# Attention and FFN layer on eight cores: steps in pairs, K, Q and V units in turn, sooner x and table pieces, zeros multiplied at first, FFN orders shifted

**Profile.** One profiled execution on the slowest core, in us unless ns is written; L12 is line 12 of the kernel. 1 busy time (PEld: TensorE's weight loads), 2 busy tenths in 40 slices (PEclk: granted clock), 3 DMA queues, 4 the chain that ended last, 5 costly groups with the idle time before them and its releaser, 6 DMA issues.

```text
span 632.0 us, 18806 instructions; the slowest of 8 cores (626.6 to 632.0 us)
## 1 busy us (share of the span) xinstructions
PE 586.3 (93%) x6656; PEld 333.2 (53%) x6656; DVE 367.3 (58%) x798; ACT 530.3 (84%) x602; POOL 29.9 (5%) x50
## 2 busy tenths in 40 slices
PE   1879999999999999999999999989998999899984
PEld 0346555666555556665547655545555545555541
DVE  0435455655688888223574275756468544778666
ACT  0325799999999999999977779999999999899964
POOL 5000100000010000000100000011001000010100
PEclk9989999999999999999999999999999999999998
DMA  7999901101331111002300000034002330234507
GB/s 121 174 231 318 248 12 36 24 29 36 68 85 36 34 36 18 2 3 35 51 2 2 2 2 3 2 69 101 36 35 69 54 82 34 60 85 96 133 37 200
DMA packets 12617, 42.67 MB, mean 68 GB/s; under 512 B 1776, under 2 KB 1904, under 8 KB 11632
## 3 DMA queue, kind: packets, MB, share of 16 engines
q0 software_dynamic: 6480, 27.27, 21.7%
q1 hardware_dynamic: 6048, 14.20, 6.6%
HBM read 43.56 MB, written 8.39 MB: 82 GB/s over the span
## 4 chain that ended last, share of the span: by engine, by line
PE 75%; DVE 6%; ACT 6%; DMA 6%; issue 5%; POOL 1%; DVEq 0%; ACTq 0%; POOLq 0%; SPq 0%
PE ps_sc L540 20%; PE ps_j L494 18%; PE ps_pv L569 17%; PE ps_j L504 9%; PE ps_j L523 7%; ACT PT L621 5%; DMA wq<-wqg 3%; DMA tab_s<-tab 2%; PE ps_sc L552 2%; DVE on_s L749 1%; PE ps_j L514 1%; DMA xr<-bfrep 1%; DVE bn L786 1%; DVE bn L787 1%; ACT yqT L602 1%
## 5 line engine op out<-in xcount | busy, mean ns | idle before, releaser
L621 ACT ACTIVATE PT<-ps_sc 128x1024 bf16<-128x1024 f32 x512 | 500.4, 1024 | 54.3 <-PE ps_sc L540 40.7
L569 PEld LDWEIGHTS ps_pv<-va,PT 128*128 128x128 bf16 x4096 | 186.9, 97 | 76.6 <-issue 10.6
L569 PE MATMUL ps_pv<-va,PT 128*128 128x65 bf16 x4096 | 203.6, 193 | 3.9 <-DVE on_s L749 3.3
L540 PE MATMUL ps_sc<-qT,kT 64*128 64x512 bf16 x896 | 174.5, 386 | 6.9 <-ACT PT L621 3.1
L494 PE MATMUL ps_j<-xT,wk 128*128 128x512 bf16 x256 | 78.5, 398 | 15.9 <-DMA xT<-xTc 14.9
L494 PE MATMUL ps_j<-xT,wq 128*128 128x512 bf16 x256 | 81.5, 392 | 0.3 <-DMA wq<-wqg 0.3
L504 PE MATMUL ps_j<-wv,xT 128*128 128x256 bf16 x512 | 74.8, 275 | 0.5 <-DMA wv<-wvg 0.5
L523 PE MATMUL ps_j<-wfq,yqT 128*128 128x512 bf16 x240 | 72.1, 383 | 2.3 <-DVE raw L679 1.2
L540 PEld LDWEIGHTS ps_sc<-qT,kT 64*128 64x128 bf16 x896 | 43.7, 92 | 38.9 <-issue 17.2
L691 DVE TENSOR_TENSOR va<-ps_j,bv_s 128x512 bf16<-128x512 f32 x32 | 22.1, 693 | 60.2 <-PE ps_j L504 42.4
L504 PEld LDWEIGHTS ps_j<-wv,xT 128*128 128x128 bf16 x512 | 41.3, 98 | 28.8 <-issue 25.2
(11 more groups left out here) (66 smaller groups left out, 315.8 us busy)
## 6 DMA issues: line engine op xcount, KB each, us to landing
xr<-x POOLq DMA_DIRECT2D x4, 2048.0 KB, 55.8
xr<-bfrep POOLq DMA_DIRECT2D x16, 512.0 KB, 5.7
out<-zf SPq DMA_DIRECT2D x15, 512.0 KB, 3.1
wst<-wfh SPq DMA_DIRECT2D x16, 256.0 KB, 2.8
xT<-xTc POOLq DMA_DIRECT2D x3, 1024.0 KB, 31.7
wk<-wkg POOLq DMA_DIRECT2D x8, 256.0 KB, 5.4
wq<-wqg POOLq DMA_DIRECT2D x8, 256.0 KB, 9.5
wv<-wvg POOLq DMA_DIRECT2D x4, 512.0 KB, 8.6
```

The costliest lines, as they stand in the source:

```text
L540: i = e.matmul(ps_sc[:, n % 2, half * 512:(half + 1) * 512], kT[r0:r0 + 64, g % 2, hp, kt * 128:(kt + 1) * 128], qT[r0:r0 + 64, q_block(2 ...
L569: i = e.matmul(ps_pv[:, half, t * 65:t * 65 + 65], PT[:, n % 4, half * 512 + t * 128:half * 512 + (t + 1) * 128], va[:, g % 2, kt, h * 65: ...
L621: e.activation(PT[:, n % 4, :], ps_sc[:, n % 2, :], AF.Exp, bias=SHIFT, scale=0.125).then_inc(exp_done, 1)
```

**Starting point.**

| | before |
|---|---|
| median of 3 runs | 633.08 us (632.3 to 633.09) |
| profiled execution | 633.54 us |
| its span (slowest core; others 626.6 to 631.8) | 632.0 us |
| TensorE busy / ScalarE busy / VectorE busy | 586.3 / 530.3 / 367.3 us |
| chain that ended last | PE 75%, DVE 6%, ACT 6%, DMA 6%, issue 5% |
| transfer engines' busy share, 8 to 80 us | 0.96 to 1.09 |
| slice 100 to 300 us: PE, ACT busy | 198.4, 190.8 us of 200 |
| slice 330 to 370 us: PE, ACT busy | 40.0, 29.7 us of 40 |
| slice 400 to 420 us: PE, ACT busy | 17.97, 17.72 us of 20 |
| slice 540 to 560 us: PE, ACT busy | 17.33, 17.82 us of 20 |

**Reference program.**

```python
# x: (8, 2048, 1024); 16 heads of 64
def attn(x):
    xq = (x @ wq_w.T + wq_b).reshape(bs, seq_len, H, HD)     # xk, xv alike
    xq = _apply_rope(xq, cos, sin)                           # xk alike
    scores = jnp.einsum('bhqd,bhkd->bhqk', q, k) / np.sqrt(HD)
    attn = jax.nn.softmax(scores.astype(jnp.float32), axis=-1)
    out = jnp.einsum('bhqk,bhkd->bhqd', attn, v)
def ffn(x):
    x_mat = quantize_e4m3(x2d, 1.0).astype(jnp.float16)
    w_mat = quantize_e4m3(weight, 1.0).astype(jnp.float16)
    out2d = (x_mat @ w_mat.T) + bias
x = _layernorm(x + attn(x))
x = _layernorm(x + ffn(x))
```

**Patch.**

- Steps 0 to 13 and 256 to 299 are taken in pairs on TensorE: both scores, then both steps' jobs, then both steps' PV.
- In steps 256 to 299 the order of units is K or Q, V, K or Q, V ... instead of five K and Q units, eight V units, five K and Q units.
- V unit 2 moves from step 3 to step 2, ahead of the K unit of chunk 1.
- x chunk 1 comes in two transfers of 256 columns; the tables of chunks 1 and 2 wait for an earlier weight each.
- TensorE begins with 24 matmuls of a zeroed buffer; its wait for the ones in `va` moves to the first PV.
- Three layernorm entries and two FFN placements move by one to four steps.

```diff
-                  (2, [("Q", 1, 0), ("K", 0, 1)]), (3, [("V", 0, 2), ("V", 0, 3)]), (4, [("K", 1, 1)]),
+                  (2, [("Q", 1, 0), ("V", 0, 2), ("K", 0, 1)]), (3, [("V", 0, 3)]), (4, [("K", 1, 1)]),
...
-_run = [("K", 6, _c) for _c in range(4)] + [("Q", 6, 0)] + [("V", 3, _i) for _i in range(8)]
-_run += [("K", 7, _c) for _c in range(4)] + [("Q", 7, 0)]
+_run = []
+for _i, _job in enumerate([("K", 6, _c) for _c in range(4)] + [("Q", 6, 0)] + [("K", 7, _c) for _c in range(3)]):
+    _run += [_job, ("V", 3, _i)]
+_run += [("K", 7, 3), ("Q", 7, 0)]
 place_run(_run, 256, 300)
...
-layernorm1((0, 1), (322, 324), 327, (328, 329), (332, 336))
+layernorm1((0, 1), (322, 324), 327, (328, 329), (335, 339))
...
-layernorm1((8, 9), (450, 453), 456, (457, 461), (459, 463))
+layernorm1((8, 9), (450, 453), 458, (459, 462), (463, 466))
...
-tile(6, 435, 3, 4)
-place(("Q", 7, 3), 449, 454)
+tile(6, 436, 3, 4)
+place(("Q", 7, 3), 450, 454)
...
+STEPS = [(-1,)] + [(_n, _n + 1) for _n in range(0, 14, 2)] + [(_n,) for _n in range(14, 256)]
+STEPS += [(_n, _n + 1) for _n in range(256, 300, 2)] + [(_n,) for _n in range(300, NEND)]
...
+            e.wait_ge(ld_wq[0], 16)
+            e.dma_start(out=tab[:, 1], in_=tab_h[:, 1]).then_inc(ld_tab[1], 16)
             e.wait_ge(ld_wq[1], 16)
-            e.dma_start(out=tab[:, 1], in_=tab_h[:, 1]).then_inc(ld_tab[1], 16)
+            e.dma_start(out=tab[:, 2], in_=tab_h[:, 2]).then_inc(ld_tab[2], 16)
             e.wait_ge(ld_x[1], 16)
-            e.dma_start(out=tab[:, 2], in_=tab_h[:, 2]).then_inc(ld_tab[2], 16)
-            e.wait_ge(ld_x[2], 16)
             e.dma_start(out=tab[:, 3], in_=tab_h[:, 3]).then_inc(ld_tab[3], 16)
...
-            for c in range(1, 4):
+            e.dma_start(out=xT[:, 1, :, 0:256], in_=xt_h[1, :, :, 0:256]).then_inc(ld_x1a, 16)
+            e.dma_start(out=xT[:, 1, :, 256:512], in_=xt_h[1, :, :, 256:512]).then_inc(ld_x[1], 16)
+            for c in range(2, 4):
                 e.dma_start(out=xT[:, c], in_=xt_h[c]).then_inc(ld_x[c], 16)
...
         @block.tensor
         def _(e):
-            e.wait_ge(ones_ok, 1)
+
+            e.wait_ge(warm_ok, 2)
+            for _ in range(24):
+                e.matmul(ps_j[:, 0, :], raw[:, 0, 0:128], raw[:, 0, :], start=True, stop=True)
...
-            for n in range(-1, NEND):
-                if 0 <= n < NSTEP:
-                    scores(n)
-                for j, lo, hi in FILL.get(n, ()):
-                    job_part(j, lo, hi)
-                for m in PV_AT.get(n, ()):
-                    pv(m)
+            for steps in STEPS:
+                for n in steps:
+                    if 0 <= n < NSTEP:
+                        scores(n)
+                for n in steps:
+                    for j, lo, hi in FILL.get(n, ()):
+                        job_part(j, lo, hi)
+                for n in steps:
+                    for m in PV_AT.get(n, ()):
+                        pv(m)
```

More of the change, by code:

```diff
@@ L349, in build_nc @@
         ld_x = [sem("ld_x%d" % c) for c in range(4)]
+        ld_x1a = sem("ld_x1a")
         ld_xr = [sem("ld_xr%d" % c) for c in range(4)]
@@ L488, in job_part @@
                             e.wait_ge(ld_wq[p % 4], 16 * (p // 4 + 1))
+                        if c == 1:
+                            e.wait_ge(ld_x1a, 16)
                         if c:
@@ L499, in job_part @@
                         e.wait_ge(ld_wv, 16 * (g + 1))
-                        if v >= 2:
+                        if v in (2, 3):
+                            e.wait_ge(ld_x1a, 16)
+                        if v >= 3:
                             e.wait_ge(ld_x[v // 2], 16)
@@ L558, in pv @@
             def pv(n):
+                if n == 0:
+                    e.wait_ge(ones_ok, 1)
                 b, kt = n // NT, n % NT
@@ L667, in _ @@
             e.memset(lnv[:, 0:1], 0.0).then_inc(warm_ok, 1)
+            e.memset(raw[:, 0, :], 0.0).then_inc(warm_ok, 1)
             def evac(j):
```

**Predicted.** The prediction took chains of waits through TensorE to bound the kernel in all three places: 633.1 - 4.0 (start) - 5.1 (pairs) - 0.8 (FFN orders) = 623.2 us, range 618.5 to 628.5.

**Outcome.** Change in run time: +0.49%.

| | before | changed |
|---|---|---|
| median (6 runs each) | 633.09 us (632.3 to 635.36) | 636.95 us (634.6 to 637.54) |
| ratio | | 1.0049, interval 1.0031 to 1.0068 |
| profiled execution; span of its slowest core | 633.54; 632.0 us | 637.16; 635.6 us |
| granted clock, mean of each core | 0.991 to 0.997 | 0.979 to 0.987 |
| mean of the eight spans, profiled execution | 629.4 us | 632.9 us |

What follows compares the result with a forecast made beforehand.

Steps and rivals of the forecast that it cites:

- x decides, the K unit still ends near 33 us: Start: with the table sooner, landing near 31 us, x chunk 1 sets the K unit's time; roped by about 36.5 us.
- the forecast of -4.0 us: Start: about 3 us of waiting and 1.65 us of slow matmuls removed, less about 0.7 us.
- 0.7 us for sharing the transfer engines: Start: deduction because the earlier table shares the transfer engines with x chunk 1.
- The gap of 2.96 us: Start: TensorE stands still 2.96 us before step 4's scores, as the K unit on x chunk 1 awaits its table.
- the slow clock behind it: Start: after the gap eight matmuls take 3.48 us, the same eight later 1.83; the 1.65 us would go away.
- 0.23 us a pair: Paired steps: turns between half-height and full-height matmuls, 0.11 and 0.12 us, paid once per pair instead of every step.
- The early pairs: Pairs at the start: seven pairs of steps were to give 1 us.
- The 1 us set aside for the turns: Block starts: 1 us off the 22 pairs' gain, because deferred PV work makes ScalarE wait.
- -4.1: Steps 256 to 299: 22 pairs give 5.1 us, less 1 us for waits at block starts.
- Zeros: Start: multiplying zeros makes the first units quick, but transfers hold what follows; nothing counted.
- the expected -0.8 us: FFN orders, around 400 to 420 and 540 to 560 us: later y and moved layernorm give back perhaps 0.8 us.
- The other side: Whole kernel: x some 4 us later, pairs losing 0.3 us each in mutual waits, about 635 us; slower 0.04.

**Why the prediction was wrong.**

**Main cause of the outcome.** The change made the kernel 0.5% slower (633.09 to 636.95 us) through two of its parts, each about 2 us: x chunk 1 in two column halves, and K, Q and V units in turn. With the chunk in one transfer the kernel took 634.71 us; with the old order of units 634.85 us; with both 632.45 us, 0.2% under the kernel before (0.998, 0.996 to 0.9999). That small rest is all that the other parts, pairs of steps, early tables, a V unit moved, zeros and FFN entries, are worth together.

**The start: "x decides, the K unit still ends near 33 us" was wrong, and the forecast of -4.0 us with it.** The prediction moved the table and left x where it was, with 0.7 us for sharing the transfer engines, but the change had also cut the transfer of x. Of the table it was right, and more: expected near 31 us, it landed at 24.3 to 25.7. In the mean of the cores step 14 began 2.1 us later than before and not some 5 us sooner. Halving the columns cuts every row of the chunk: 2048 packets of 512 bytes at 73 ns instead of 128 of 8192 bytes at 750 ns, which is 9.3 against 6.0 us of all 16 engines, on engines already full. The second half landed at 35.2 us in the mean of the cores, where the whole chunk had landed at 29.8. With one transfer it landed at 31.7, with the tables asked for late but the halves kept at 35.3: the halves, not the tables, are the cause of 3.5 of the 5.4 us. The Trainium skill, "DMA: Bandwidth & Descriptors", Specifications, gives 512 bytes as the least transfer for line rate. Here 512-byte packets moved 7.0 bytes a ns and 8192-byte packets 10.9, so the measurement says that 512 is not yet enough on this path (GpSimd's queue, f32 in HBM to bf16 in SBUF, all 16 engines busy). The remaining 1.9 us of the chunk's delay were not isolated: with the chunk whole, the tables asked for earlier are the only transfers that still differ from before, but no run had the whole chunk with late tables.

**The start was also read on the wrong core.** The gap of 2.96 us and the slow clock behind it (3.48 instead of 1.83 us) were those of the slowest core. Step 4 started its exponential at 40.8 us there, but at 36.7 to 38.5 on six of the eight, where the gap was 1.0 to 1.7 us, and only three cores had the slow clock. A gain read on the worst core is capped by the next one. In the changed kernel the longer wait for x brought the slow clock to all eight; with the tables late and x in halves, two cores that waited for 1.0 and 2.2 us only kept the fast one. And by the trace the V unit put ahead of the K unit delays what the scores wait for by 1.7 us, more where the clock is low: even with x whole, steps 0 to 4 took 15.4 us against 14.2. No run put that V unit back.

**The saving of a pair was right, the price of a block turn was not.** 0.23 us a pair was forecast from 0.11 us at the scores and 0.12 us behind them; 0.21 us was measured for nearly every pair, and its two halves are in the trace: the scores of a pair take 0.54 us where two steps took 0.64, jobs and PV 1.90 where they took 2.02. The Trainium skill, "TensorEngine Tiling (Array Packing)", Key Properties, says that a change of the tiling mode drains TensorE. By that rule a pair drains half as often, and the trace agrees with these 0.22 us. The early pairs did what was expected of them (1 us): steps 4 to 14 took 25.4 us, against 26.5 before on the five cores whose clock had not fallen. The 1 us set aside for the turns of steps 256 to 299 was too little. After a turn PV is put off, so the exponential of a pair's second step waits for PV behind two steps of jobs, and TensorE's next scores wait for ScalarE, 1.6 us in four waits; and at the first turn TensorE, now faster, meets an eviction that VectorE makes only after the block's division and a rope (1.2 us, 0.5 before). With the old order of units steps 256 to 300 took 60.1 us against 61.4 before: -1.3 us, where -4.1 had been forecast for them. Since 22 pairs at 0.21 us make 4.6, the turns took back about 3.3 us and not 1. With units in turn, taking the first six steps of each block one at a time made the first two turns as short as before.

**The order of units was not counted at all.** It only rearranges work, so the sum held no term for it. But it puts a K unit, instead of a V unit, just before the block turn at step 288. A V unit needs one eviction of 0.69 us; a K unit needs its eviction and then a rope of about 2 us, which stands on VectorE behind the block's division (1.9 us) and ahead of the next eviction. VectorE even stood idle for 2.40 us ahead of that division, waiting for PV, with the K unit evicted and its rope next in line behind the division. TensorE, with two PSUM banks for jobs, waits for that eviction. Steps 292 to 294 took 3.10 us before, 5.23 changed (4.85 on the six cores without a fall of the clock), 5.33 with units in turn and no pairs, 3.17 with pairs and the old order: the order alone makes it.

**Zeros: rightly counted as nothing.** Without them the kernel took 636.56 us. The granted clock was at 1.2 GHz again from 12.6 to 19.4 us, as TensorE stood for 2.5 us twice while x chunk 0 came, and what follows waits for transfers anyway.

**FFN entries: the expected -0.8 us was not seen.** In the traces with the new entries, cores whose clock did not fall took 0.4 us less for steps 324 to 474 (164.1 against 164.5 us, medians), but 0.2 us less for steps 324 to 504. The profiled execution of the changed kernel took 1.0 us more for steps 300 to 511 all the same, because steps 402 to 408, untouched by the change, took 8.4 instead of 7.0 us on seven of eight cores: the granted clock fell to 1.2 GHz there, where TensorE has idle stretches of 0.3 to 0.7 us. Before, one core had that. Seven cores are not typical of this code: seven other kernels with the same entries had it on two to four cores, and two of them took 231.8 us for steps 300 to 511, as before (231.9). With the old entries the kernel took 637.74 us, so the entries are not to blame. Why the clock fell more often than before stays open.

**The metric is the slowest core.** Over all executions with the cores' spans on record (43 of the kernel before, six of the changed one) the mean core lost 1.9 us (629.8 to 631.7), the slowest core 3.2 us (631.7 to 635.0). What now differs more from core to core is the time at which x lands (28.6 to 31.0 us before, 32.8 to 36.9 changed), and the falls of the clock; that these make the difference was not tested.

**The other side was half seen.** The prediction named as the strongest way to be slower that the halved transfer and the earlier tables bring x some 4 us later while pairs cost 0.3 us each, and put that at about 635 us, with a chance of 0.04 for any slower kernel. The first half came true (5.4 us for chunk 1, 4 us for the chunks behind it), the second did not, since pairs save 0.21 us. That 635 lies near the measured 636.95 is in part luck: the cost of the order of units was in neither account.

**What to carry to other kernels.**

When a load is cut to bring a piece sooner, look at what the cut does to the contiguous run of each row; on full transfer engines more packets can delay the last piece by more than the first one gains (here the first half came about 1 us sooner, and the halves made the second 3.5 us later). A cut along a dimension that keeps the runs long was not tried. When units of work are reordered at equal length, follow the in-order engine that evicts them: the unit with the long tail must not end just before that engine's own long job. Read a gap on all cores before counting it as a gain, since the slowest core's gap is capped by the second slowest.

**What the runs showed of the hardware.**

- The second half of the split chunk landed 7.3 us after the first on core 5 (29.6 and 36.9 us), although both are of one size and were asked for 0.9 us apart.
- Multiplying zeros brought the high clock: 24 matmuls of 512 columns took 7.24 us, where eight take 3.4 us at the low clock and 1.83 at the high one, so over half of them ran at the high clock. The first four matmuls on x then took 1.02 us, 1.86 before. Two idle stretches of 2.5 us later it was low again.
- With the 24 zero matmuls ahead, steps 110 to 122, some 160 us later, took 12.55 us; in the kernel before, and in the changed kernel without them, 12.90. The 0.35 us lie in one step, on all eight cores, and nothing of the change acts there. The cause was not looked for.
